# A GNN layer on a dense 8192 x 8192 adjacency matrix, one core: the kernel rebuilt without loops, with TensorE transposing one column tile in four

## The chip, the cores and the metric

One core of one Trainium2 chip. The metric is the device time of one execution in microseconds: 2129.93 us, the median of 3 runs (2127.85 to 2131.04).

## The reference

The input x is 8192 x 128, adj is 8192 x 8192, both fp32. All of adj is read; it is used once as it stands and once transposed.

```python
h = maximum(layernorm(x), 0)
deg = sum(A, axis=1); A_norm = A / where(deg > 0, deg, 1)
x + A_norm(adj) @ h @ W_in + A_norm(adj.T) @ h @ W_out
```

The sums of the rows of adj are the degrees of the first term, the sums of its columns those of the second. Both divisions and both projections are done on the 8192 x 128 results, after the large products.

## The kernel before

**Precision.** The products run in TensorE's single-pass fp32 form (fp32r). So each operand is split into a high part (a copy by ScalarE with rounding, which also sums the tile for the degrees) and a low part (the operand less its high part). Each product is three matmuls: high by high, high by low, low by high.

**Tiles.** A panel is 512 rows of adj; there are 16. In a panel the work goes by units of 128 rows by 512 columns, 64 of them. Each unit k has two sides. The row side takes a natural tile (row_tile), splits it to row_hi and row_lo, and multiplies it by hp, h of the panel's own rows, into out2 (512 columns of adj.T @ h, added to acc2 in SBUF over the panels). The column side takes a transposed tile: 128 columns of adj by the 512 rows of the panel. It is split into col_hi and col_lo and multiplied by h of those columns into out1 (adj @ h of the panel, which collects over all 64 units).

**Transposes.** Columns are taken in pairs of 512. For the even ones TensorE transposes a quarter of the columns of the tile even (every fourth column, 16 bytes apart) into the PSUM bank tr; that is the units of even k, four transposes each (line 272). For the odd ones, odd k, VectorE transposes 32 x 32 blocks (line 666) from squares: the same part of adj loaded once more, each quadrant of 32 partitions with another 128 columns, in pieces of 512 bytes. The result col_t is in SBUF, written scattered.

**Engines.** SP issues all loads of adj (lines 222, 229, 235). ScalarE makes row_hi (431) and col_hi (442) and issues small loads and stores of rows. The unit's row_lo is made by GpSimd (258) for odd k, for the first eight k, and for all of panel 0; else by VectorE (684). VectorE also makes col_lo (690), adds out2 to acc2 once per four units (590), copies h of the panel (656, 657) and finishes rows (619, 646). TensorE takes each unit's row matmuls (326 to 332) with the transposes of two units ahead between them, then its column matmuls (347 to 349).

**Order.** It is written out by hand: each engine has one stream, and semaphores join them. The rings row_hi, row_lo, col_hi and col_lo have four slots, so ScalarE can be at most four units ahead of TensorE; tr and col_t have two slots each. Panel 0 also makes h from x (layernorm on VectorE, lines 499 to 545), the last panel also projects and finishes the columns (`project_chunk`, `finish_chunk`). Panel 0 and panel 15 are written out; panels 1 to 14 are one hardware loop on each engine (`Fori`).

Of the kernel before, what the change touches and what calls it, by code (L numbers as in the profile page):

```python
# [5 lines left out]
P = 128  # L36
S = 32
LN_EPS = 1e-5


def gnn_layer_kernel(nc: bass.Bass, x: bass.AP, adj: bass.AP, w_in: bass.AP, w_out: bass.AP, out: bass.AP):
# [7 lines left out]
    Q = 4  # L49
    BW = Q * P  # L50
    PANELS = N // BW
    BLOCKS = N // BW
    PAIRS = BLOCKS // 2
    TILES = N // P
    UNITS = Q * BLOCKS
    HALF = UNITS // 2
    POOL_UNITS = HALF + Q
    PAIR = 2 * Q
    BUFS = 2
    RING = 4  # L60
    AHEAD = 2
    LAST = PANELS - 1
    X_GROUPS = [(0, 2), (2, 4), (4, 6), (6, 8), (8, 12), (12, BLOCKS)]
    assert D == P and PANELS == BLOCKS and PAIRS % BUFS == 0 and UNITS % RING == 0

    x_chunks = x.rearrange("(k p c) d -> k p (c d)", p=P, c=Q)
    out_chunks = out.rearrange("(k p c) d -> k p (c d)", p=P, c=Q)
    adj_panels = adj.rearrange("(n p c) j -> n p c j", p=P, c=Q)
    adj_squares = adj.rearrange("(n i r) j -> n r i j", i=BW // S, r=S)

    y_dram = nc.dram_tensor("y_rows", [PANELS, P, Q * D], F32, kind="Internal").ap()

    ctx = ExitStack()
    with ctx:
# [10 lines left out]
        h_hi = sb("h_hi", [P, TILES, D], F32R)  # L85
        h_lo = sb("h_lo", [P, TILES, D], F32R)
# [5 lines left out]
        rowsum = sb("rowsum", [P, Q, BLOCKS])  # L92


        even = sb("even", [P, BUFS, Q, BW])
        odd = sb("odd", [P, BUFS, Q, BW])
        squares = sb("squares", [P, BUFS, BW // S, P])
        col_t = sb("col_t", [P, 2, BW])
# [4 lines left out]
        hp_hi = sb("hp_hi", [P, Q, D], F32R)  # L103
        hp_lo = sb("hp_lo", [P, Q, D], F32R)
        chunk = sb("chunk", [P, 2, Q, D])
        rows = sb("rows", [P, Q, D])
        out1_sb = sb("out1_sb", [P, BW])
        stats = sb("stats", [P, 2 * Q, 6])
# [4 lines left out]
        newton = sb("newton", [P, 2, 2 * Q])  # L113

        row_deg, row_max, row_safe, row_rdeg = (sb(n, [P, Q]) for n in ("row_deg", "row_max", "row_safe", "row_rdeg"))
        col_deg, col_max, col_safe, col_rdeg = (sb(n, [P, 2 * Q]) for n in ("col_deg", "col_max", "col_safe", "col_rdeg"))
        x_sb = acc2[:, :].rearrange("p (t d) -> p t d", d=D)


        tr = [pb("tr0"), pb("tr1")]  # L120
        out2 = [pb("out2a"), pb("out2b")]
        out1 = pb("out1")
        proj_rows = pb("proj_rows")
        proj_cols = [pb("proj_cols0"), pb("proj_cols1")]


        x_loaded = [sem(f"x_loaded{g}") for g in range(len(X_GROUPS))]
        w_loaded = sem("w_loaded")
        even_loaded = [sem("even_loaded0"), sem("even_loaded1")]
        odd_loaded = [sem("odd_loaded0"), sem("odd_loaded1")]  # L130
# [3 lines left out]
        y_loaded = [sem("y_loaded0"), sem("y_loaded1")]  # L134
        out_stored = [sem("out_stored0"), sem("out_stored1")]
        ident_zeroed = sem("ident_zeroed")
        ident_ready = sem("ident_ready")
        last_zeroed = sem("last_zeroed")
# [5 lines left out]
        hp_copied = sem("hp_copied")  # L144
        transposed = sem("transposed")
        col_t_done = sem("col_t_done")
        row_hi_done = sem("row_hi_done")
        row_lo_dve = sem("row_lo_dve")
        row_lo_pool = sem("row_lo_pool")
# [10 lines left out]
        rowsum_read = sem("rowsum_read")  # L160

# [4 lines left out]
        def wait(eng, semaphore, value):  # L166

            if not isinstance(value, int) or value > 0:
                eng.wait_ge(semaphore, value)

        def first_panel(p):
            return isinstance(p, int) and p == 0

        def on_pool(p, k):
            return first_panel(p) or k % 2 == 1 or k < PAIR

        def row_lo_count(p, k):

            if first_panel(p):
                return k + 1
            before = sum(on_pool(None, other) == on_pool(None, k) for other in range(k))
            if on_pool(p, k):
                return UNITS + POOL_UNITS * (p - 1) + before + 1
            return (UNITS - POOL_UNITS) * (p - 1) + before + 1

        def loads_of_slot(p, m):

            return PAIRS // BUFS * p + m // BUFS + 1  # L190

        def row_tile(k):

            source = even if k % PAIR < Q else odd
            return source[:, k // PAIR % BUFS, k % Q, :]

        def col_tile(k):

            return 2 * (k // PAIR) + k % 2, k % PAIR // 2

        def tile_columns(cols, c):

            return cols.rearrange("p (i c) -> p c i", c=Q)[:, c]


        @block.sync
        def _(sp):
            def load_x(g):
                first, end = X_GROUPS[g]
                sp.dma_start(x_sb[:, Q * first:Q * end, :].rearrange("p (k c) d -> p k (c d)", c=Q),  # L210
                             x_chunks[first:end].rearrange("k p e -> p k e")).then_inc(x_loaded[g], 16)

            def load_pairs(p):

                for m in range(PAIRS):
                    slot = m % BUFS
                    before = UNITS * p + PAIR * (m - BUFS)
                    col = 2 * m * BW


                    wait(sp, col_used, before + Q + 1)
                    sp.dma_start(even[:, slot], adj_panels[p][:, :, col:col + BW]).then_inc(even_loaded[slot], 16)
                    if first_panel(p) and m == 0:
                        load_x(1)

                    wait(sp, col_used, before + PAIR - 1)
                    for a in range(Q):
                        quad = col + BW + P * a
                        sp.dma_start(squares[S * a:S * a + S, slot], adj_squares[p][:, :, quad:quad + P]
                                     ).then_inc(squares_loaded[slot], 16)  # L230
                    if first_panel(p) and m < 2:
                        load_x(m + 2)

                    wait(sp, col_used, before + PAIR)
                    sp.dma_start(odd[:, slot], adj_panels[p][:, :, col + BW:col + 2 * BW]
                                 ).then_inc(odd_loaded[slot], 16)
                    if first_panel(p) and m in (1, 2):
                        load_x(m + 3)

            load_x(0)  # L240
            load_pairs(0)
            with sp.Fori(1, PANELS) as p:
                load_pairs(p)


        @block.gpsimd
        def _(pool):
            nc.gpsimd.memset(ident[:, :], 0.0).then_inc(ident_zeroed, 1)
            pool.wait_ge(ident_zeroed, 1)
            nc.gpsimd.affine_select(out=ident[:, :], in_=ident[:, :], compare_op=ALU.not_equal, fill=1.0, base=0,  # L250
                                    pattern=[[-1, P]], channel_multiplier=1).then_inc(ident_ready, 1)

            def split_units(p):
                for k in range(UNITS):
                    if on_pool(p, k):

# [6 lines left out]
            with pool.Fori(1, PANELS) as p:  # L263
                split_units(p)
# [486 lines left out]
```

## Time and profile before

| What | Value |
|---|---|
| runs, median (lowest to highest) | 2129.93 us (2127.85 to 2131.04) |
| profiled execution, first to last instruction | 2127.5 us |
| VectorE busy | 97% |
| TensorE matmul busy | 85% |
| ScalarE busy | 64% |
| GpSimd busy | 37% |
| granted TensorE clock, mean | 0.984 of full |
| DMA moved | 424.33 MB, mean 199 GB/s |

The profiled execution's time is told only as its span; the profile shows nothing outside it. An engine's busy share is the part of the span in which it executes something. Matmuls overlap and their ends are modelled, so their pace is read from the distance of starts, not from durations.

### The profile page before, as it was taken

The numbers are of one execution on the slowest core, as the hardware profiler recorded it, in microseconds if no ns is written. First come the engines' busy times: TensorE is split into PE (matmuls) and PEld (weight loads), VectorE is DVE, ScalarE is ACT, GpSimd is POOL, SyncE is SP. The second block draws the span as 40 slices with busy tenths as digits, with TensorE's granted clock in tenths as the row PEclk, the third lists the DMA queues.
The fourth block names the chain that finished last, engine by engine and source line by source line (L and its number), as shares of the span: only waits on it lengthen the run. The fifth ranks groups of instructions, "written<-read, shape, count | busy, mean of one in ns | idle before, by whom it ended". The sixth has DMA issues, their size and how long they took to land.

```text
span 2127.5 us, 35325 instructions
## 1 busy us (share of the span) xinstructions
PE 1801.6 (85%) x8448; PEld 1503.3 (71%) x8448; DVE 2061.0 (97%) x2806; ACT 1352.5 (64%) x4152; POOL 795.4 (37%) x610
## 2 busy tenths in 40 slices
PE   5878888888888888888888888888888888888999
PEld 4667776767676776767777677777777777677888
DVE  8999999999999999999999999999999999999999
ACT  4667666666666666666666666666666666666665
POOL 3555333343433434333343433433334343333432
PEclk9899999999999999999999999999999999999999
DMA  9648768777777777776777677677777767777784
GB/s 264 175 143 216 193 193 213 194 200 200 191 199 205 199 197 192 208 204 188 204 194 205 178 218 206 188 202 190 211 198 197 207 184 203 202 202 195 216 250 155
DMA packets 416977, 424.33 MB, mean 199 GB/s; under 512 B 13408, under 2 KB 275808, under 8 KB 416864
## 3 DMA queue, kind: packets, MB, share of 16 engines
q1 hardware_dynamic: 407648, 406.90, 70.6%
q10 hardware_dynamic: 9216, 16.39, 2.2%
q14 instruction: 99, 0.81, 0.1%
q8 instruction: 14, 0.23, 0.0%
HBM read 415.11 MB, written 8.13 MB: 199 GB/s over the span
## 4 chain that ended last, share of the span: by engine, by line
DVE 38%; issue 29%; PE 19%; ACT 10%; ACTq 2%; DVEq 1%; DMA 0%; SPq 0%
DVE row_lo L684 15%; ACT col_hi L442 8%; DVE acc L590 6%; DVE col_t L666 6%; DVE col_lo L690 6%; PE tr L272 4%; PE out2a L326 3%; PE out2b L326 2%; ACT row_hi L431 2%; PE out2a L332 2%; PE out2a L329 2%; DVE chunk L537 1%; PE out2b L332 1%; PE out2b L329 1%; PE out L347 1%
## 5 line engine op out<-in xcount | busy, mean ns | idle before, releaser
L258 POOL TENSOR_TENSOR row_lo<-even,row_hi 128x512 fp32r<-128x512 f32 x302 | 398.6, 1322 | 694.7 <-ACT row_hi L431 694.6
L258 POOL TENSOR_TENSOR row_lo<-odd,row_hi 128x512 fp32r<-128x512 f32 x302 | 396.4, 1314 | 626.4 <-ACT row_hi L431 626.3
L442 ACT ACTIVATE col_hi<-tr 128x512 fp32r<-128x512 f32 x512 | 306.0, 598 | 490.8 <-PE tr L272 490.6
L666 DVE STREAM_TRANSPOSE col_t<-squares 128x512 f32<-128x512 f32 x512 | 587.5, 1147 | 3.0 <-DMA squares<-in_adj 2.6
L272 PE MATMUL tr<-ident,even 128*128 128x128 f32 x2048 | 561.1, 274 | 8.0 <-DMA even<-in_adj 8.0
L690 DVE TENSOR_TENSOR col_lo<-col_t,col_hi 128x512 fp32r<-128x512 f32 x512 | 481.3, 940 | 18.2 <-ACT col_hi L442 11.7
L347 PE MATMUL out<-col_hi,h_hi 128*128 128x512 f32 x1024 | 454.3, 444 | 29.2 <-DVE col_lo L690 29.1
L442 ACT ACTIVATE col_hi<-col_t 128x512 fp32r<-128x512 f32 x512 | 320.6, 626 | 177.9 <-DVE col_t L666 175.6
L272 PEld LDWEIGHTS tr<-ident,even 128*128 128x128 f32 x2048 | 410.4, 200 | 27.7 <-issue 8.0
L349 PE MATMUL out<-col_hi,h_lo 128*128 128x512 f32 x1024 | 409.9, 400 | 0.0
L348 PE MATMUL out<-col_lo,h_hi 128*128 128x512 f32 x1024 | 406.5, 397 | 0.0
L690 DVE TENSOR_TENSOR col_lo<-tr,col_hi 128x512 fp32r<-128x512 f32 x512 | 345.6, 675 | 35.1 <-ACT col_hi L442 35.1
L326 PE MATMUL out2a<-row_hi,hp_hi 128*128 128x512 f32 x512 | 232.3, 454 | 165.8 <-DVE row_lo L684 117.6
L431 ACT ACTIVATE row_hi<-even 128x512 fp32r<-128x512 f32 x512 | 317.1, 619 | 64.2 <-issue 62.6
L326 PE MATMUL out2b<-row_hi,hp_hi 128*128 128x512 f32 x512 | 229.1, 447 | 119.2 <-DVE row_lo L684 119.2
L431 ACT ACTIVATE row_hi<-odd 128x512 fp32r<-128x512 f32 x512 | 317.4, 620 | 6.9 <-DMA out<-chunk 6.2
L326 PEld LDWEIGHTS out2a<-row_hi,hp_hi 128*128 128x128 f32 x512 | 98.2, 192 | 221.0 <-DVE row_lo L684 126.3
L347 PEld LDWEIGHTS out<-col_hi,h_hi 128*128 128x128 f32 x1024 | 196.2, 192 | 69.3 <-DVE col_lo L690 40.7
L684 DVE TENSOR_TENSOR row_lo<-odd,row_hi 128x512 fp32r<-128x512 f32 x210 | 233.7, 1113 | 0.0
L684 DVE TENSOR_TENSOR row_lo<-even,row_hi 128x512 fp32r<-128x512 f32 x210 | 232.8, 1108 | 0.0
L332 PE MATMUL out2a<-row_hi,hp_lo 128*128 128x512 f32 x512 | 228.3, 446 | 0.0
L349 PEld LDWEIGHTS out<-col_hi,h_lo 128*128 128x128 f32 x1024 | 196.1, 191 | 45.5
(55 smaller groups left out, 2261.6 us busy)
## 6 DMA issues: line engine op xcount, KB each, us to landing
even<-in_adj SPq DMA_DIRECT2D x128, 1024.0 KB, 5.3
squares<-in_adj SPq DMA_DIRECT2D x512, 256.0 KB, 4.5
odd<-in_adj SPq DMA_DIRECT2D x128, 1024.0 KB, 7.4
rows<-in_x ACTq DMA_DIRECT2D x16, 256.0 KB, 2.8
y_rows<-rows ACTq DMA_DIRECT2D x15, 256.0 KB, 3.3
chunk<-y_rows ACTq DMA_DIRECT2D x15, 256.0 KB, 4.7
out<-chunk ACTq DMA_DIRECT2D x15, 256.0 KB, 2.7
acc<-in_x SPq DMA_DIRECT2D x4, 512.0 KB, 8.6
```

The costliest lines, as they stand in the source:

```text
L258: nc.gpsimd.tensor_tensor(row_lo[:, k % RING, :], row_tile(k), row_hi[:, k % RING, :].bitcast(F32), ALU.subtract).then_inc(row_lo_pool, 1)
L272: return nc.tensor.transpose(tr[k // 2 % 2][:, P * t:P * t + P], tile_columns(source, col_tile(k)[1]), ident[:, :])
L326: nc.tensor.matmul(o2, hp_hi[:, q, :], row_hi[:, slot, :], start=q == 0, stop=False)
L332: nc.tensor.matmul(o2, hp_lo[:, q, :], row_hi[:, slot, :], start=False, stop=q == Q - 1).then_inc(row_used, 1)
L347: nc.tensor.matmul(o1, h_hi[:, t, :], col_hi[:, slot, :], start=k == 0, stop=False)
L348: nc.tensor.matmul(o1, h_hi[:, t, :], col_lo[:, slot, :], start=False, stop=False)
L349: nc.tensor.matmul(o1, h_lo[:, t, :], col_hi[:, slot, :], start=False, stop=k == UNITS - 1).then_inc(col_used, 1)
L431: nc.scalar.activation(row_hi[:, slot, :], row_tile(k), ACT.Copy, accum_out=rowsum[:, q, b:b + 1]).then_inc(row_hi_done, 1)
L442: nc.scalar.activation(col_hi[:, slot, :], source, ACT.Copy, accum_out=colsum[:, Q * c + tile, bass.ds(p, 1)]).then_inc(col_hi_done, 1)
L666: nc.vector.transpose(col_t[:, k // 2 % 2, :].rearrange("p (t m) -> p m t", t=Q), tile).then_inc(col_t_done, 1)
L684: nc.vector.tensor_tensor(row_lo[:, slot, :], row_tile(k), row_hi[:, slot, :].bitcast(F32), ALU.subtract).then_inc(row_lo_dve, 1)
L690: nc.vector.tensor_tensor(col_lo[:, slot, :], source, col_hi[:, slot, :].bitcast(F32), ALU.subtract).then_inc(col_lo_done, 1)
```

## The change

The kernel is written anew around the same splits and products:

- All panels and units are written out; there is no hardware loop.
- Columns are taken in groups of 1024 (G = 8 tiles). TensorE transposes two of the eight tiles (units u with u % 4 == 0), VectorE the other six, from squares whose four quadrants hold 192 consecutive columns each (pieces of 768 bytes). All transposes write one of four PSUM banks, stage.
- Rows are assigned to partitions plainly ("(n q p)"), so TensorE's source is unstrided. The column tiles of VectorE come in another order of the columns; h, x, y and out are loaded and stored in this order by six DMAs per 1024 rows, four of them on 32 partitions.
- GpSimd makes every row_lo. The copies of h are replaced: h goes to DRAM in panel 0 and each panel's part is loaded to hp ahead of time.
- Two quadrants of squares are issued by SP, two by ScalarE. Loads of y and stores of out move from ScalarE to SP.
- The addition to acc2 is two instructions. In the last panel one buffer of 1024 rows (chunk) serves load, finish and store.
- PSUM: four banks stage, two out2, two out1; the projections use the out1 bank that is free.

The core of the diff (`load_squares` stands there as on SP; ScalarE's is the same with quadrants 2 and 3, called after its last unit of each group of eight. In `add_out2` the first pair `sums, bank` is 128 columns, the second 384):

```diff
+PE_TILES = 2
-        even = sb("even", [P, BUFS, Q, BW])
-        odd = sb("odd", [P, BUFS, Q, BW])
-        col_t = sb("col_t", [P, 2, BW])
+        natural = sb("natural", [P, 2, Q, CB])
+        squares = sb("squares", [P, 2, I_BLOCKS, SQ])
+        stage = [pb(f"stage{i}") for i in range(STAGES)]
...
+        def by_pe(u):
+            return u % (G // PE_TILES) == 0
...
+            def load_natural(g, s):
+                p, b = g // BLOCKS, g % BLOCKS
+                col = CB * b + BW * s
+                wait(sp, row_lo_done, G * (g - 2) + Q * s + Q)
+                wait(sp, pe_transposed, pe_count(G * (g - 2)) + PE_HALF * (s + 1))
+                sp.dma_start(natural[:, g % 2, :, BW * s:BW * s + BW],
+                             adj_panels[p][:, :, col:col + BW]).then_inc(nat_sem(g, s)[0], 16)
+            def load_squares(g):
+                p, b = g // BLOCKS, g % BLOCKS
+                wait(sp, dve_transposed, dve_count(G * (g - 1)))
+                for a in (0, 1):
+                    col = run_start(b, a)
+                    sp.dma_start(squares[S * a:S * a + S, g % 2], adj_squares[p][:, :, col:col + SQ]
+                                 ).then_inc(squares_loaded[g % 2], 16)
...
+            def store_h(b):
+                sp.wait_ge(h_done, 2 * b + 2)
+                for s in range(2):
+                    sp.dma_start(plain_rows(h_dram, b, s), plain_tiles(h_words, b, s)).then_inc(h_stored, 16)
+                for a in range(Q):
+                    sp.dma_start(run_rows(h_dram, b, a), run_tiles(h_words, b, a)).then_inc(h_stored, 16)
+            def load_hp(p):
+                sp.wait_ge(h_stored, 16 * COPIES * (p // 2 + 1))
+                wait(sp, row_used, UNITS * (p - 1))
+                sp.dma_start(hp[:, p % 2].bitcast(F32).rearrange("p q h d -> p q (h d)"),
+                             h_rows[p]).then_inc(hp_loaded[p % 2], 16)
...
+            load_block(0)
+            load_x(2)
+            load_block(1)
+            store_h(0)
+            load_hp(0)
+            load_hp(1)
...
+                    if p == LAST:
+                        if b >= 3:
+                            store_out(b - 3)
+                        if b >= 2:
+                            load_y(b - 2)
...
+            for u in range(TOTAL):
+                pool.wait_ge(row_hi_done, u + 1)
+                nc.gpsimd.tensor_tensor(row_lo[:, u % RING, :], row_tile(u), row_hi[:, u % RING, :].bitcast(F32),
+                                        ALU.subtract).then_inc(row_lo_done, 1)
...
+                transposes = ahead < TOTAL and by_pe(ahead)
+                if k == 0:
+                    pe.wait_ge(hp_loaded[p % 2], 16 * (p // 2 + 1))
...
+            for p in range(PANELS):       # ScalarE
+                    split(p, k)
+                    g = BLOCKS * p + k // G
                    if k % G == G - 1 and g + 2 < PANELS * BLOCKS:
+                        load_squares(g + 2)
...
+            def transpose_squares(u):
+                wait(dve, col_lo_done, u - STAGES + 1)
+                n = S * dve_count(kk)
+                nc.vector.transpose(stage[u % STAGES][:, :].rearrange("p (i r) -> p i r", r=S),
+                                    squares[:, slot, :, n:n + S]).then_inc(dve_transposed, 1)
+            def split(p, k):
+                if u + AHEAD < TOTAL and not by_pe(u + AHEAD):
+                    transpose_squares(u + AHEAD)
+                dve.wait_ge(col_hi_done, u + 1)
+                nc.vector.tensor_tensor(col_lo[:, slot, :], stage[u % STAGES][:, :], col_hi[:, slot, :].bitcast(F32),
+                                        ALU.subtract).then_inc(col_lo_done, 1)
+                elif q == 1 and b > 0:
+                    add_out2(p, b - 1)
+            def add_out2(p, b):
+                dve.wait_ge(row_used, UNITS * p + Q * b + Q)
+                nc.vector.tensor_tensor(sums, bank, sums, ALU.add)
+                nc.vector.tensor_tensor(sums, bank, sums, ALU.add).then_inc(acc2_added, 1)
```

## Rows read from the trace of the kernel before

**Rows 1.** The page, parts 1 and 4: busy time by engine; the chain.
```profile
PE 1801.6 (85%) x8448; PEld 1503.3 (71%) x8448; DVE 2061.0 (97%) x2806; ACT 1352.5 (64%) x4152; POOL 795.4 (37%) x610
...
DVE 38%; issue 29%; PE 19%; ACT 10%; ACTq 2%; DVEq 1%; DMA 0%; SPq 0%
```

**Rows 2.** Windows (busy us, clock, DMA share, GB/s): panels 0, 1, 15, tail.
```profile
0.00:171.00 171.00, 125.71 (x511) 97.53 (x512) 160.63 (x361) 99.99 (x296) 87.26 (x70) 0.93 0.70 196
171.00:300.40 129.40, 109.80 (x526) 91.43 (x524) 127.49 (x160) 83.70 (x257) 46.90 (x36) 1.00 0.75 205
1983.10:2118.80 135.70, 131.74 (x638) 116.66 (x637) 134.50 (x242) 83.64 (x257) 49.28 (x36) 1.00 0.75 216
2118.80:2127.50 8.70, 4.94 (x26) 4.71 (x25) 5.17 (x22) 0.60 (x1) 0.00 (x0) 0.92 0.24 90
```

**Rows 3.** Groups by line: count, busy us, mean ns, idle before.
```profile
L666 DVE STREAM_TRANSPOSE col_t<-squares 128x512 f32<-128x512 f32 x512 | 587.5, 1147 | 3.0 <-DMA squares<-in_adj 2.6 <-DVE acc L719 0.4
...
L690 DVE TENSOR_TENSOR col_lo<-col_t,col_hi 128x512 fp32r<-128x512 f32 x512 | 481.3, 940 | 18.2 <-ACT col_hi L442 11.7
...
L258 POOL TENSOR_TENSOR row_lo<-odd,row_hi 128x512 fp32r<-128x512 f32 x302 | 396.4, 1314 | 626.4 <-ACT row_hi L431 626.3
L690 DVE TENSOR_TENSOR col_lo<-tr,col_hi 128x512 fp32r<-128x512 f32 x512 | 345.6, 675 | 35.1 <-ACT col_hi L442 35.1
...
L684 DVE TENSOR_TENSOR row_lo<-odd,row_hi 128x512 fp32r<-128x512 f32 x210 | 233.7, 1113 | 0.0
...
L590 DVE TENSOR_TENSOR acc<-out2b,acc 128x512 f32<-128x512 f32 x121 | 81.9, 677 | 0.0
...
L657 DVE CAST hp_lo<-h_lo 128x128 fp32r x56 | 37.5, 669 | 0.0
...
L656 DVE CAST hp_hi<-h_hi 128x128 fp32r x56 | 24.8, 443 | 0.0
```

**Rows 4.** Timeline (start, us): GpSimd without gaps; GpSimd beside VectorE.
```profile
19.67 3.74 POOL L258 TENSOR_TENSOR row_lo<-even,row_hi 128x512 fp32r<-128x512 f32 x3 [6.04 <-ACT row_hi L431]
...
1001.98 1.28 POOL L258 TENSOR_TENSOR row_lo<-even,row_hi 128x512 fp32r<-128x512 f32 x1 [1.93 <-ACT row_hi L431]
...
1002.15 1.65 DVE L684 TENSOR_TENSOR row_lo<-even,row_hi 128x512 fp32r<-128x512 f32 x1
```

**Rows 5.** The tile squares: its DMA issues on SP, ns min/median/max.
```profile
L229 SPq DMA_DIRECT2D squares<-in_adj x512: 312/347/3088, 2.6 to 2087.4; - x171
```

**Rows 6.** Timeline of TensorE: a unit with transposes, then one without.
```profile
1007.10 0.27 PE L272 MATMUL tr<-ident,even 128*128 128x128 f32 x1
1007.12 0.48 PE L326 MATMUL out2b<-row_hi,hp_hi 128*128 128x512 f32 x1
...
1008.94 0.40 PE L326 MATMUL out2b<-row_hi,hp_hi 128*128 128x512 f32 x1
...
1010.34 0.27 PE L272 MATMUL tr<-ident,even 128*128 128x128 f32 x1
```

**Rows 7.** Timeline of TensorE in the tail: a strided and an unstrided projection.
```profile
2119.08 1.91 PE L295 MATMUL proj_cols<-w_out_sb,acc 128*128 128x128 f32 x8
2120.82 1.06 PE L286 MATMUL proj_rows<-w_in_sb,out_sb 128*128 128x128 f32 x8
```

**Rows 8.** Timeline of ScalarE at a loop head.
```profile
301.51 0.63 ACT L431 ACTIVATE row_hi<-even 128x512 fp32r<-128x512 f32 x1 [4.61 <-issue]
```

**Rows 9.** Window behind that loop head.
```profile
300.40:310.00 9.60, 6.90 (x28) 5.50 (x27) 7.16 (x11) 6.30 (x20) 6.33 (x5) 0.82 0.89 219
```

**Rows 10.** Windows of the loads (length, clock, DMA share, GB/s): even; squares; odd.
```profile
1010.50:1013.80 3.30, 1.00 0.94 308
1015.00:1020.00 5.00, 1.00 1.14 231
1020.00:1022.70 2.70, 1.00 0.97 343
```

**Rows 11.** Timeline of TensorE at the start: the first matmul that accumulates.
```profile
16.45 0.76 PE L326 MATMUL out2a<-row_hi,hp_hi 128*128 128x512 f32 x1 [7.12 <-DVE hp_lo L657]
```

More of the change, by code:

```diff
@@ L166, in wait @@
         def wait(eng, semaphore, value):
-            if not isinstance(value, int) or value > 0:
+            if value > 0:
                 eng.wait_ge(semaphore, value)
[L171 to L203, printed above, removed]
+        def by_pe(u):
+            return u % (G // PE_TILES) == 0
+        def pe_count(u):
+            return -(-u // (G // PE_TILES))
@@ L206, in _ @@
         @block.sync
         def _(sp):
[L208 to L238, printed above, removed]
@@ new lines, in load_y, with store_out @@
+            def load_y(b):
+                wait(sp, out_stored, 16 * COPIES * b)
+                sp.wait_ge(y_stored, 16 * (2 * b + 2))
+                for s in range(2):
+                    sp.dma_start(plain_tiles(chunk, 0, s), plain_rows(y_dram, b, s)).then_inc(y_loaded, 16)
+                for a in range(Q):
+                    sp.dma_start(run_tiles(chunk, 0, a), run_rows(y_dram, b, a)).then_inc(y_loaded, 16)
+            def store_out(b):
+                sp.wait_ge(cols_added, 2 * b + 2)
+                for s in range(2):
+                    sp.dma_start(plain_rows(out, b, s), plain_tiles(chunk, 0, s)).then_inc(out_stored, 16)
+                for a in range(Q):
+                    sp.dma_start(run_rows(out, b, a), run_tiles(chunk, 0, a)).then_inc(out_stored, 16)
@@ L246, in _ @@
+            for b in range(BLOCKS, BLOCKS + 3):
+                store_out(b - 3)
+                if b - 2 < BLOCKS:
+                    load_y(b - 2)
+            sp.wait_ge(out_stored, 16 * COPIES * BLOCKS)
+            sp.wait_ge(y_stored, 16 * PANELS)
         @block.gpsimd
@@ L352, in _ @@
             pe.wait_ge(ident_ready, 1)
             pe.wait_ge(w_loaded, 32)
-            wait_transpose(0, 0)
-            for t in range(Q - 1):
-                transpose(0, t)
-            transpose(0, Q - 1).then_inc(transposed, 1)
-            multiply_units(0)
-            with pe.Fori(1, LAST) as p:
-                multiply_units(p)
-            multiply_units(LAST, last=True)
-            project_chunk(BLOCKS - 2)
+            for u in range(AHEAD):
+                if by_pe(u):
+                    wait_transpose(u)
+                    for q in range(Q - 1):
+                        transpose(u, q)
+                    transpose(u, Q - 1).then_inc(pe_transposed, 1)
@@ new lines, in _ @@
+            for p in range(PANELS):
+                for k in range(UNITS):
+                    if p > 0 and k == G:
+                        project_panel(p - 1)
+                    if p == LAST and k >= G and k % G in (3, 5):
+                        c = 2 * (k // G - 1) + (k % G == 5)
+                        if c == 0:
+                            pe.wait_ge(rows_added, LAST)
+                        else:
+                            pe.wait_ge(cols_added, c)
+                        project_chunk(c, out1[1 - LAST % 2])
+                    multiply(p, k)
```

561 lines of the change are left out of this document (283 added, 278 removed).

## The prediction

> **What bounds the kernel now.** I read the page's busy line first: VectorE is busy 97% of the span, TensorE 85%, ScalarE 64%, GpSimd 37% [rows 1]. The chain that ended last says less than it seems: 38% VectorE, 29% "issue"; under it lies one queue that is never empty. Then the span cut into its stages: panel 0 with the start 171.0 us, an inner panel 129.4 us of which VectorE works 127.5, the last panel 135.7, a tail of 8.7 [rows 2]. 171.0 + 14 x 129.4 + 135.7 + 8.7 = 2127.0, so the sum over stages is the profiled span (2127.5; the median of the runs is 2129.9, so I add 2.4 at the end). An inner panel is 64 units: 2.02 us each, set by VectorE.
>
> What fills VectorE is in the groups by line [rows 3]: 512 transposes at 1147 ns, 512 subtractions col_lo from an SBUF transpose at 940 and 512 from PSUM at 675, 420 row_lo at 1.11, the additions to acc at 678, and the copies of h. The gap between 940 and 675 is a lock: a row_lo on VectorE that starts at 1002.15 while GpSimd's runs from 1001.98 for 1.28 takes 1.65 us instead of about 0.65 [rows 4]. Operations that have one operand in PSUM show no such spread.
>
> **The change, per inner panel of 64 units.**
>
> *VectorE.* From 127.5 us busy: the 28 row_lo go (28 x 1.11 = 31.1); the eight copies of h go (24.8 + 37.5 us over 14 panels = 4.4) [rows 3]; all col_lo now read a PSUM stage, so 32 of them fall from 0.94 to 0.675 (8.5). The additions to acc become two instructions, of 128 and 384 columns, per block of four units: the same columns and one more fixed cost, bounded by nothing and 0.3 us; I take 0.15, 16 x 0.15 = 2.4. The transposes go from 32 to 48. Without a new duration: 127.5 - 31.1 - 4.4 - 8.5 + 2.4 + 16 x 1.15 = 104.3 us. The duration is the unknown. The old one reads its words 16 bytes apart and scatters them; the new one reads runs of 32 words and writes 32 words in a row into PSUM. Bounds: 1.15 (nothing gained) and 0.65 (about the 0.675 of a 512-column operation without a lock). I take 0.65, since all other 512-column operations stand there and the row of 1.147 is the only one with scattered words: 104.3 - 48 x 0.5 = 80.3 us, 1.25 a unit. A write into PSUM could cost more than one into SBUF; the acc and col_lo rows touch both and are equal within 5 ns, so nothing for that.
> Beside this stands a rule of the Trainium skill, "Advanced Engine Details and Errata", SBUF Cachelines: an operand needs at least two hits on a 16-byte line to run at full rate. By it the old transposes pay and the new ones don't, which gives the 80.3; if it did not hold here the sum would be the 104.3. This trace has only the old form and so can't decide.
>
> *GpSimd* gets all 64 row_lo. Three without a gap took 3.74 us [rows 4], 1.25 each, the mean is 1.31 [rows 3]: 80 to 84 us a panel. No operation of VectorE with two SBUF operands is left in an inner panel's path except small ones, so the lock costs GpSimd nothing either.
>
> *ScalarE* keeps its two copies per unit: 83.7 us a panel [rows 2]. New on its queue are two DMA issues per eight units; an issue of a squares piece takes 0.35 us in the median [rows 5], so 16 x 0.35 = 5.6, or 89 us. Behind them wait row_hi and col_hi, then GpSimd and TensorE; with a ring of four units and 98 us of TensorE (below), that is hidden.
>
> *TensorE.* A unit without transposes starts its six matmuls within 1.40 us (1008.94 to 1010.34), one with four transposes takes 1.84 (1007.10, where its first transpose starts just ahead of the matmul at 1007.12, to 1008.94) [rows 6]. One unit of four now carries them: (1.84 + 3 x 1.40) / 4 = 1.51 us. A transpose adds 0.11 us although its source is strided; unstrided fp32 passes of 128 columns run at the same pace (eight in 1.05 us with a last one of 0.27: 0.78 / 7 = 0.11) [rows 7], so the plain source saves nothing. 64 x 1.51 + 1.05 for the projection = 97.7 us. TensorE was late on VectorE before; with VectorE at 80 and the others below 90 it is the engine that ends last.
>
> *The loops.* Unrolled, the heads of the loop go: ScalarE sat idle 4.61 us at one, and TensorE's granted clock over the next 9.6 us was 0.82 of full [rows 8, 9]. I count nothing extra, as 97.7 is without them. The unrolled streams must all be fetched; bounded by nothing and one such 4.6 us a panel. I take nothing.
>
> *DMA.* Per eight units 2.10 MB of natural blocks and 1.57 MB of squares, 3.67 MB, where there were 1.57. Blocks ran at 343 GB/s (6.1 us). The squares of 512-byte pieces ran at 231 GB/s with the DMA share above 1 [rows 10]. If bytes limit them, 1.57 MB take 6.8 us: 12.9 us per eight units, 1.61 a unit. If packets do (2048 as before, each now 768 bytes), 5.0 us: 11.1, 1.39 a unit. The middle, 1.50, lies just below TensorE, so the two will rub: I take 1.53 a unit, 99 us a panel with the projection. This is the thinnest cover in the forecast.
> The Trainium skill has a rule against the second queue, "DMA: Bandwidth & Descriptors", Rules for kernel authors: transfers to disjoint partition halves, or spread over issuing engines, don't gain bandwidth, they use the same 16 engines. By it the squares stay at their 231 GB/s and the 1.61 holds; its result is the second rival. No run yet shows two load queues together.
>
> *Start and panel 0.* The first matmul that accumulates starts at 16.45 us [rows 11]. Now it waits for hp, which comes by DMA from h stored to DRAM behind blocks 0 and 1 and x on the SP queue: 7.34 MB of two blocks of eight units and 1.57 MB of x ahead of it, 8.9 MB at 281 GB/s [rows 10], 32 us. Bounds 16 and 40, I take 32. VectorE was busy 160.6 of the 171 us [rows 2]; it loses 32 x 1.15 of transposes and gains 48 x 0.65 (-6), loses the copies (-4) and the lock on col_lo (-8): 142. It idled 10 us, and idles some 16 more at the start, as it can be only four units ahead of TensorE: 142 + 10 + 16 = 168. The stores of h load DMA as well: 170, no gain. Bounds 155 and 190.
>
> *Last panel.* 99, plus 14 projections of chunks in line with TensorE (1.91 us each when the weights were strided, 1.05 unstrided [rows 7]; the new source is unstrided: 15 us), and waits for y: one buffer serves all, six DMA issues out and six in between two uses; I take 5. 119, bounds 110 and 145. *Tail.* 8.7 before; now the last rows go to DRAM and come back before the last two chunks: two more round trips, some 9 us: 18.
>
> **Sum**: 170 + 14 x 99 + 119 + 18 = 1693, + 2.4 = 1695 us. All of it is the cut from 2.02 to 1.53 a unit in 15 panels.
>
> **Rivals.**
> 1. *The transposes keep their 1.15 us* and VectorE stays the bound: 104.3 a panel, 15 x 5.3 = 80 more, and 24 in panel 0: 1800 us. For it: no row of before shows a transpose of any other form than the one at 1147, so it may be its own rate. Against: scattered words are its one peculiarity. 0.17.
> 2. *DMA ends last.* All three stretches of the loads are 3.10 MB in 11.0 us, 281 GB/s [rows 10]; two groups of eight units need 7.34 MB, 26.1 us, 1.63 a unit, 104 a panel: +5 x 15, and some 10 in panel 0: 1780 us. For it: DMA share was 0.75 at 205 GB/s in an inner panel [rows 2], and 3.67 MB per 12.2 us is 300. Against: larger pieces, and two queues that fill two quadrants at once. 0.18.
> 3. *Slower than before: ScalarE blocks in its DMA issues.* The same issue took up to 3.09 us where SP's queue was full at the start [rows 5]. ScalarE spends 10.5 us on eight units; a group took 16.2 before. It decides from (16.2 - 10.5) / 2 = 2.9 us an issue in every group; at 3.5 us the panel is 8 x 17.5 = 140 us and the kernel 170 + 15 x 140 + 38 = 2310 us. Against: the backlog then was that of the whole start, now 1024 packets on its own queue. 0.04.
> 4. *The change doesn't do what it says*: TensorE doesn't reach its pace, since the unrolled streams stall on fetches or waits on the ring cost a little everywhere, +4.6 a panel and more: 1765 and up. 0.06.
> The forecast, TensorE or a draw of it with DMA, has 0.55; its own range is 1665 to 1730. The range to state reaches over rivals 1, 2 and 4: 1650 to 1815. Differences under 0.2% (4 us) can't be told from none: faster 0.95, same 0.01, slower 0.04.
>
> **What would show it.** Right: TensorE above 90% busy, VectorE near 65%, transposes near 0.65 us, GpSimd's mean 1.3, an inner panel of 98 to 100 us with TensorE waiting for hardly anything. Wrong in the transpose: a mean near 1.15 and VectorE at 97% again. Wrong in DMA: waits of transposes or of row_hi for squares and natural, a DMA share near 1, and with TensorE's waits a lower granted clock. Wrong in ScalarE's queue: squares issues there of 3 us. Wrong at the ends: a first accumulating matmul far from 32 us, or a last panel over 130.

## The result and the profile after

The changed kernel takes 2265.54 us (median of 4 runs, 2258.78 to 2275.57), the kernel before beside it 2130.48. The ratio is 1.0636, 95% interval 1.0601 to 1.0671: slower, where 1695 us (1650 to 1815) was forecast. The profiled execution spans 2257.0 us. In three of the variants below (a3, c3, c4) the runs spread by more than 1.5%; there the range stands in place of a ratio, and only what the whole range bears is read from it.

The page of the kernel after: busy time by engine, TensorE's granted clock and the DMA share in 40 slices, then the queues (packets, MB, share of 16 engines). It answers to [rows 1].

```profile
PE 1746.1 (77%) x7424; PEld 1366.3 (61%) x7424; DVE 1401.7 (62%) x2754; ACT 1292.0 (57%) x4167; POOL 1299.0 (58%) x1030
...
PEclk9897999889898988999999889989988988898888
DMA  9999999999999999999999999999999999999874
...
q1 hardware_dynamic: 312800, 397.65, 77.3%
q10 hardware_dynamic: 154176, 110.05, 24.6%
```

No engine is full: VectorE fell from 97% to 62%. The DMA line reads 9 nearly to the end instead, and the two queues (q1 is SP's, q10 ScalarE's) sum to over 100% of the 16 DMA engines. Stage by stage, as in [rows 2] (busy us by engine, clock, DMA share, GB/s):

```profile
0.00:221.00 221.00, 117.90 (x449) 87.50 (x449) 140.00 (x370) 98.96 (x311) 84.66 (x70) 0.89 0.93 224
...
2085.60:2238.50 152.90, 123.49 (x562) 99.42 (x563) 113.33 (x237) 80.37 (x257) 81.12 (x64) 0.88 0.76 201
2238.50:2257.00 18.50, 4.24 (x30) 3.50 (x28) 5.34 (x23) 0.60 (x1) 0.00 (x0) 0.71 0.39 100
```

Panel 0 ends at 221.0, panel 14 at 2085.6: an inner panel takes (2085.6 - 221.0) / 14 = 133.2 us, against 129.4 before and 99 forecast. That is 16.6 us for each group of eight units. The four parts are 221 + 14 x 133.2 + 152.9 + 18.5 = 2257. Of the 564 us over the forecast of 1693 for the span, 14 x (133.2 - 99) = 479 are in the inner panels.

The groups by line and form, which answer to [rows 3] (count, busy us, mean ns, idle before):

```profile
L287 POOL TENSOR_TENSOR row_lo<-natural,row_hi 128x512 fp32r<-128x512 f32 x1024 | 1298.3, 1294 | 935.9 <-ACT row_hi L445 934.5
L661 DVE TENSOR_TENSOR col_lo<-stage,col_hi 128x512 fp32r<-128x512 f32 x1024 | 688.7, 673 | 210.6 <-ACT col_hi L453 210.2
...
L650 DVE STREAM_TRANSPOSE stage<-squares 128x512 f32<-128x512 f32 x768 | 542.2, 706 | 584.0 <-DMA squares<-in_adj 584.0
```

The transposes are as cheap as hoped: 706 ns where 1147 stood. And they are what waits: 584 us for squares. The view of waits says who passes that on (us in total, times, longest us):

```profile
DVE stage L650 <- DMA squares<-in_adj: 584.0, 106, 13.7
ACT col_hi L453 <- PE stage L295: 433.9, 239, 4.1
...
PE out1a L355 <- DVE col_lo L661: 229.6, 64, 10.3
...
PE out1b L355 <- DVE col_lo L661: 179.5, 45, 11.6
```

106 waits in 128 groups: in most groups VectorE stands still once, for some 5.5 us, ScalarE's col_hi behind it, and TensorE's column matmuls behind that, 409 us in all. One such group in the timeline of VectorE (start, us), then of TensorE:

```profile
1010.07 0.67 DVE L661 TENSOR_TENSOR col_lo<-stage,col_hi 128x512 fp32r<-128x512 f32 x1
1017.00 0.73 DVE L650 STREAM_TRANSPOSE stage<-squares 128x512 f32<-128x512 f32 x1 [6.25 <-DMA squares<-in_adj]
...
1018.35 0.79 PE L355 MATMUL out1a<-col_hi,h_all 128*128 128x512 f32 x1 [4.21 <-DVE col_lo L661]
```

What the transfers do meanwhile is in windows of the same kernel. They answer to [rows 10] (the last three figures are clock, DMA share and GB/s; the first window is 1200 us of inner panels):

```profile
400.00:1600.00 1200.00, 964.96 (x4097) 755.80 (x4096) 734.01 (x1367) 713.70 (x2308) 726.75 (x576) 0.90 1.06 228
1004.00:1009.00 5.00, 5.00 (x26) 4.07 (x25) 4.82 (x10) 3.22 (x11) 3.34 (x4) 1.00 1.08 159
1009.40:1011.40 2.00, 2.00 (x10) 1.64 (x9) 1.34 (x4) 1.72 (x6) 2.00 (x3) 1.00 1.05 325
1012.00:1016.00 4.00, 2.14 (x11) 1.39 (x9) 0.00 (x0) 0.00 (x0) 0.04 (x1) 1.00 1.11 212
1018.00:1024.00 6.00, 5.02 (x11) 3.56 (x12) 5.22 (x11) 5.47 (x18) 4.70 (x4) 0.50 1.07 196
```

The DMA engines are busy nearly all the time (share 1.06 over the 1200 us), but move 228 GB/s where 300 were needed: fast in stretches, then down to 159. The last row shows a second effect: after the 4.21 us wait TensorE runs at the lower level of its clock (0.50 of 2.4 GHz) for some 6 us. DMA is busy all through that row, but not behind it. SP issues the next natural loads only at 1024.33, as each waits for GpSimd's row_lo to free its buffer (233 such waits, 1111 us in all), and DMA runs partly empty. The issue in SP's timeline, then two windows (clock, DMA share, GB/s):

```profile
1024.33 8.27 SPq L203 DMA_DIRECT2D natural<-in_adj  x2
```
```profile
1024.00:1025.00 1.00, 0.85 0.33 72
1025.00:1026.00 1.00, 1.00 0.66 132
```

So in this group the slow stretch is followed by lost transfer time too. With a mean share of 1.06 such gaps can be only a small part of the loss; no run held the clock up to price them.

### The profile page after: what moved, and what is told of

Same layout as the page of the kernel before. It is cut to its first block and busy times, and to the rows that moved or that the text cites. A ratio compares the mean times of both kernels' runs of the same rounds, so it can differ in the third digit from the quotient of the medians.

```text
span 2257.0 us, 26447 instructions
## 1 busy us (share of the span) xinstructions
PE 1746.1 (77%) x7424; PEld 1366.3 (61%) x7424; DVE 1401.7 (62%) x2754; ACT 1292.0 (57%) x4167; POOL 1299.0 (58%) x1030
## 5 line engine op out<-in xcount | busy, mean ns | idle before, releaser
L287 POOL TENSOR_TENSOR row_lo<-natural,row_hi 128x512 fp32r<-128x512 f32 x1024 | 1298.3, 1294 | 935.9 <-ACT row_hi L445 934.5
L453 ACT ACTIVATE col_hi<-stage 128x512 fp32r<-128x512 f32 x1024 | 609.4, 595 | 716.2 <-PE stage L295 433.9
L650 DVE STREAM_TRANSPOSE stage<-squares 128x512 f32<-128x512 f32 x768 | 542.2, 706 | 584.0 <-DMA squares<-in_adj 584.0
L661 DVE TENSOR_TENSOR col_lo<-stage,col_hi 128x512 fp32r<-128x512 f32 x1024 | 688.7, 673 | 210.6 <-ACT col_hi L453 210.2
L445 ACT ACTIVATE row_hi<-natural 128x512 fp32r<-128x512 f32 x1024 | 643.3, 628 | 167.8 <-issue 119.2
L355 PE MATMUL out1a<-col_hi,h_all 128*128 128x512 f32 x512 | 237.7, 464 | 229.6 <-DVE col_lo L661 229.6
L355 PE MATMUL out1b<-col_hi,h_all 128*128 128x512 f32 x512 | 232.2, 454 | 179.5 <-DVE col_lo L661 179.5
L295 PE MATMUL stage<-ident,natural 128*128 128x128 f32 x1024 | 279.0, 273 | 13.7 <-DMA w_out_sb<-in_L_gnn_W_out 13.7
L336 PE MATMUL out2a<-row_hi,hp 128*128 128x512 f32 x512 | 243.7, 476 | 45.0 <-DMA hp<-h_rows 31.7
L342 PE MATMUL out2a<-row_hi,hp 128*128 128x512 f32 x512 | 234.7, 458 | 0.0
L357 PE MATMUL out1a<-col_hi,h_all 128*128 128x512 f32 x512 | 217.0, 424 | 0.0
L336 PE MATMUL out2b<-row_hi,hp 128*128 128x512 f32 x512 | 216.1, 422 | 0.1
L357 PE MATMUL out1b<-col_hi,h_all 128*128 128x512 f32 x512 | 213.5, 417 | 0.0
L342 PE MATMUL out2b<-row_hi,hp 128*128 128x512 f32 x512 | 212.9, 416 | 0.0
## 6 DMA issues: line engine op xcount, KB each, us to landing
squares<-in_adj SPq DMA_DIRECT2D x256, 384.0 KB, 14.4
rows<-in_x ACTq DMA_DIRECT2D x16, 256.0 KB, 15.8
```

Source lines behind the costliest of these rows:

```text
L287: nc.gpsimd.tensor_tensor(row_lo[:, u % RING, :], row_tile(u), row_hi[:, u % RING, :].bitcast(F32), ALU.subtract).then_inc(row_lo_done, 1)
L295: return nc.tensor.transpose(stage[u % STAGES][:, P * q:P * q + P], natural[:, u // G % 2, q, col:col + P], ident[:, :])
L336: nc.tensor.matmul(o2, hp[:, p % 2, q, 0, :], row_hi[:, slot, :], start=q == 0, stop=False)
L342: nc.tensor.matmul(o2, hp[:, p % 2, q, 1, :], row_hi[:, slot, :], start=False, stop=q == Q - 1).then_inc(row_used, 1)
L355: nc.tensor.matmul(o1, h_all[:, t, 0, :], col_hi[:, slot, :], start=k == 0, stop=False)
L357: nc.tensor.matmul(o1, h_all[:, t, 1, :], col_hi[:, slot, :], start=False, stop=k == UNITS - 1).then_inc(col_used, 1)
```

## The experiments

Two kinds of loads share the DMA engines: *natural* (128 partitions at a time, pieces of 2 KB) and *squares* (32 partitions at a time, pieces of 768 bytes). "Period" below is the time of eight units, from the ends of panels 0 and 14 (for a1: (2012.6 - 240.0) / 14 / 8 = 15.8 us). TensorE's own period, from the rows that the prediction used, is 12.1 us with PE_TILES = 2 and 13.0 with 4; a2 and d4 below measure 12.0 and 13.0.

**First four: queue, volume, tile count, width.**

a1, all squares on SP's queue:
```diff
-                for a in (0, 1):
+                for a in range(Q):
...
-                    if k % G == G - 1 and g + 2 < PANELS * BLOCKS:
-                        load_squares(g + 2)
```


> All four quadrants of squares are issued by SP, none by ScalarE; the rest is the changed kernel (2265 us). After: DMA share near 1 all the time at 226 GB/s, stretches with only squares in flight 140 to 165 GB/s. Theory Q (two queues that hold squares at once disturb each other): the squares go back to the 231 GB/s of before, eight units then take 12.9 us of DMA, about 1780 us. Theory P (the 32 partitions a piece goes to limit it) and theory S (the 768-byte pieces limit it): 2200 to 2350 us, squares-only stretches still near 150 GB/s.

Measured: 2213.72 us, ratio 1.0394 (1.0377 to 1.0411), period 15.8 us, as theories P and S had it. The second queue costs 2%; it is not the main loss.

a2, squares loaded twice only:
```diff
             def load_squares(g):
-                wait(sp, dve_transposed, dve_count(G * (g - 1)))
+                if g > 1:
+                    return
...
-                    if k % G == G - 1 and g + 2 < PANELS * BLOCKS:
-                        load_squares(g + 2)
```


> Squares are loaded for the first two groups only; later transposes read the old contents (this leaves out 201 MB of loads and gives wrong column tiles). All theories that put the loss on the squares' DMA: 1600 to 1720 us, TensorE at 1.51 us a unit, no waits for squares, natural near 340 GB/s, granted clock near 1. Rival (the engines' coupling, or fetching of the unrolled streams, costs the time): stays over 1900 us.

Measured: 1655.05 us, ratio 0.7768 (0.7755 to 0.7781). Its windows: 1200 us of inner panels, and 3 us in which only natural is in flight.

```profile
400.00:1600.00 1200.00, 1195.42 (x5703) 973.44 (x5702) 1024.60 (x1925) 968.67 (x3176) 999.25 (x792) 1.00 0.64 188
...
1014.00:1017.00 3.00, 3.00 (x15) 2.49 (x14) 3.00 (x7) 3.00 (x11) 2.94 (x3) 1.00 0.85 304
```

TensorE is busy 1195 of 1200 us at full clock. An inner panel is (1515.3 - 170.5) / 14 = 96.1 us. So the coupling of the engines, the depth of the rings and the unrolled streams cost nothing that shows here; the loss needs the squares' loads.

a3, `PE_TILES = 4`, which also makes the pieces 512 bytes:


> PE_TILES = 4: TensorE transposes every second unit, VectorE the others; squares pieces are 512 bytes (as before the change) and 134 MB instead of 201. TensorE's bound is 1.62 us a unit, 104.7 us a panel. Theory S (768 bytes are the cause): squares at 231 GB/s again, DMA 10.6 us per eight units, TensorE ends last, about 1780 us. Theory P or Q: bytes per partition stream stay at 150 GB/s: 6.1 + 7.0 = 13.1 us per eight units, about 1830 to 1870 us; the stretches with only squares tell.

Measured: 1898.27 us (1870.48 to 1912.84), period 13.6 us, with squares waits of 136 us. Faster than both kernels, with DMA at 242 GB/s still the bound. That is far from the 1780 of theory S, and just above the 1830 to 1870 of P and Q.

a4, the same regions of adj written to 128 partitions:
```diff
-                    sp.dma_start(squares[S * a:S * a + S, g % 2], adj_squares[p][:, :, col:col + SQ]
+                    sp.dma_start(squares[:, g % 2, Q * a:Q * a + Q, :], adj_panels[p][:, :, col:col + SQ]
...
```


> Each squares DMA takes the same part of adj in 512 pieces of 768 bytes, but spreads them over 128 partitions with four pieces each instead of 32 partitions with sixteen (the tile's content is then in another order, so the column side computes something else). Theory P (32 partitions at a time): squares rise to 300 GB/s or more, DMA 11 us per eight units, 1700 to 1750 us. Theories S and Q: no change, 2200 to 2300 us.

Measured: 1694.16 us, ratio 0.7953 (0.7940 to 0.7967). The same bytes, packets and queues as the changed kernel, in its groups and windows:

```profile
L650 DVE STREAM_TRANSPOSE stage<-squares 128x512 f32<-128x512 f32 x768 | 541.4, 705 | 21.6 <-DMA squares<-in_adj 21.6
```
```profile
400.00:1600.00 1200.00, 1190.58 (x5656) 969.01 (x5655) 1015.70 (x1903) 966.13 (x3164) 996.13 (x789) 1.00 1.00 315
1532.70:1673.00 140.30, 119.22 (x574) 96.70 (x573) 111.73 (x236) 80.45 (x257) 81.38 (x65) 0.93 0.75 228
```

315 GB/s instead of 228, the wait for squares 21.6 us instead of 584, and TensorE is the bound. The width of the destination is one difference. But a4 also reads adj in another order, so four more runs were made.

**Next four: what about the narrow load is slow.**

b1, sixteen neighbouring rows for each partition: `adj.rearrange("(n r i) j -> n r i j", ...)` in place of `"(n i r) j -> n r i j"`:


> Squares still go to 32 partitions at a time in 768-byte pieces, but a partition's sixteen pieces come from sixteen rows in a row (32 KB apart) instead of rows 1 MB apart (the order of the rows on the column side is then another one). Theory D (the destination of 32 partitions is the limit): 2180 to 2320 us as changed. Rival R (the order in which adj is read is the limit; the wide variant changed that too): 1690 to 1850 us.

Measured: 2240.64 us, ratio 1.0520 (1.0457 to 1.0583). The reading order is worth about 1%.

b3, 64 partitions, eight pieces each:
```diff
+    adj_64 = adj.rearrange("(n i r) j -> n r i j", i=8, r=64)
...
+                    sp.dma_start(squares[64 * (a // 2):64 * (a // 2) + 64, g % 2, 8 * (a % 2):8 * (a % 2) + 8, :],
+                                 adj_64[p][:, :, col:col + SQ]).then_inc(squares_loaded[g % 2], 16)
```


> The same bytes and pieces, each DMA to 64 partitions with eight pieces (partitions 0 to 63 by SP, 64 to 127 by ScalarE; content in another order). Wide (128) gave 1694 us, 32 gave 2265. Theory D as a limit of the two partitions that each DMA engine then writes: halfway or better, 1700 to 1900 us. Theory D as the port rule of the Trainium skill's page SBUF - State Buffer, by which partitions 0 to 63 reach no more ports than 0 to 31: 2150 to 2300 us. Rival R (reading order): 1700 us, since neighbours are again one row apart per partition.

Measured: 2240.01 us, ratio 1.0501 (1.0478 to 1.0523). 64 partitions gain 1% on 32; 128 gain a quarter. So the time does not simply fall with the number of partitions. The Trainium skill has this as a rule, "SBUF — State Buffer", Door 1: The DMA port swizzle: partitions 0 to 31 and 0 to 63 reach the same eight of 16 ports, and only all 128 reach all. The step from 32 to 64 to 128 here agrees with it (2265, 2240, 1694 us).

b4, pieces that start at multiples of 1024 bytes (`CB * b + 256 * a` as first column):


> As the changed kernel, but each 768-byte piece starts on a multiple of 1024 bytes (columns 256a of the 1024, so other columns are loaded than the ones wanted). If the start of a piece inside its row matters (768-byte steps now start at 512, 1280, 2560 and 3328 bytes): under 2050 us. If only the destination or the length matters: 2200 to 2320 us.

Measured: 2252.28 us, ratio 1.0508 (1.0432 to 1.0585). The start of a piece is worth about 1%.

b5, pieces cut to 512 bytes (`0:P` of the 192 columns):


> As the changed kernel, but each piece is cut to its first 512 bytes (two of six column tiles' data are left out; the transposes read old tiles instead); TensorE's work is unchanged. A piece took 35 ns of an engine at 512 bytes before the change and about 83 ns at 768 after. If a packet to 32 partitions costs that much only at 768 bytes: 2048 packets in 5 us, DMA 11 us per eight units, 1690 to 1760 us. If the two queues or the layout made it slow at any length: bytes at 150 GB/s, 7.0 + 6.1 = 13.1 us per eight units, 1830 to 1900 us.

Measured: 1893.44 us, ratio 0.8872 (0.8853 to 0.8891), period (1727.3 - 196.2) / 14 / 8 = 13.7 us. Natural alone takes 5.8 us of it (2.10 MB at the 360 GB/s of e1 below), which leaves 7.9 for 1.05 MB: 133 GB/s. In the changed kernel 16.6 - 5.8 = 10.8 us are left for 1.57 MB: 146 GB/s. Both run 2048 packets of squares a group, so the cost goes with bytes, not with packets. (These two rates put the whole loss on the squares; how it is really shared stands under e1.)

**Then: order in the queue, and longer pieces.** c1 and c2 are full kernels.


> PE_TILES = 4 and all quadrants of squares issued by SP. With two queues PE_TILES = 4 took 1898 us. Theory M (squares that run beside natural loads slow them, so an order one after the other is better): natural at 360 GB/s 5.8 us, squares at 200 GB/s 5.2 us, 11.0 us per eight units, under TensorE's 13.0: about 1790 us. Rival (the narrow destination costs the same wherever it stands in the queues): 1860 to 1910 us.

Measured (c1): 1852.56 us, ratio 0.8687 (0.8673 to 0.8702); two queues (a3) took 1870 to 1913. It lies between the two expectations, near the rival's.

c2, `for a in (0, 2, 1, 3)`:


> As c1, but SP issues the quadrants in the order 0, 2, 1, 3, so that neighbours in the queue lie in different halves of the partitions. If a limit per half of the partitions is what binds and engines run ahead into the next piece: 30 to 80 us faster than c1. If the engines work off each piece together: equal to c1 within 1%.

Measured: 1835.63 us, ratio 0.8606 (0.8591 to 0.8620): 17 us (0.9%) under c1, inside the 1% of the second expectation, though clear of the noise. Its period, 13.1 us, is close to TensorE's own 13.0, so a larger gain in the transfers could hardly show here.

c3, b5's cut pieces on one queue:


> PE_TILES = 2 with pieces cut to 512 bytes (a third of the squares' data left out, as in the run with cut pieces on two queues, 1893 us) and all on SP. TensorE's bound is 12.1 us per eight units. Theory M: 11.0 us of DMA, about 1700 to 1740 us. Rival: 1860 to 1900 us.

Measured: 1844.07 us (1816.21 to 1852.44), 41 to 77 us under b5. One queue is better, but theory M's 1700 to 1740 isn't reached; the time lies under the rival's range.

c4, 1536 pieces of 1024 bytes:


> As the changed kernel with two queues and the same bytes, but in 1536 pieces of 1024 bytes per eight units instead of 2048 of 768 (twelve rows of each 32, whole 256-column stretches: other data is loaded). If bytes into 32 partitions are what counts: unchanged, 2200 to 2300 us. If each packet has its price whatever its length: three quarters of the squares' time, 2000 to 2100 us. If only a length that is no power of two is dear: below 1950 us.

Measured: 2253.75 us (2210.48 to 2276.70). The same bytes in fewer packets take about the same time, in line with b5.

**Last: is it the narrow load alone, or what stands beside it?** d1, d2 and d3 load natural for the first two groups only (`if g > 1: return` in load_natural). d1 has the two queues of the changed kernel, d2 has SP's alone, d3 has SP's alone with the quadrants in the order 0, 2, 1, 3.


> Natural blocks are loaded for the first two groups only (268 MB of loads left out, the data on both sides is stale); squares as in the changed kernel on two queues, nothing beside them. If mixing with natural loads slows the squares: 218 to 231 GB/s while they run, about 7 us per group, time about 1650 us. If 768-byte pieces into 32 partitions are slow alone: 145 GB/s, about 11 us per group, just under TensorE's 12.1, time 1650 to 1720 us. The rate in the windows tells.

> As d1 with all squares on SP's queue. If two queues with different halves help at all: d1 shows more GB/s than this one. If the destination limits by itself: the same, 130 to 150 GB/s.

> As d2 with the quadrants in the order 0, 2, 1, 3. c2 was 17 us (0.9%) faster than c1 by this order. If halves can run side by side: 10% or more above the rate of d2.

Measured: 1665.58 (ratio 0.7816, 0.7800 to 0.7831), 1678.22 (0.7875, 0.7859 to 0.7891) and 1674.29 us (0.7857, 0.7841 to 0.7872). While the squares run (windows of d1, then of d2):

```profile
1013.00:1018.00 5.00, 5.00 (x26) 4.03 (x25) 4.05 (x9) 3.94 (x14) 4.13 (x4) 1.00 1.01 261
```
```profile
1006.00:1012.00 6.00, 6.00 (x30) 4.86 (x29) 5.05 (x10) 4.94 (x19) 5.12 (x5) 1.00 1.08 225
```

Alone, 768-byte pieces into 32 partitions run at 225 GB/s on one queue, as the 231 of [rows 10], and at 261 on two, above what I expected of either. So two halves on two queues do gain something (16%) when nothing else is there. Alternating whole quadrants on one queue does not. In d3, four microseconds of squares alone:

```profile
1010.00:1011.00 1.00, 1.00 1.11 223
1011.00:1012.00 1.00, 1.00 1.11 224
1012.00:1013.00 1.00, 1.00 1.11 213
1013.00:1014.00 1.00, 1.00 1.16 235
```

The 145 GB/s is not the rate of such a load alone.

e1 keeps both kinds apart, with all squares on SP's queue in the order 0, 2, 1, 3 (the first addition stands in load_natural, the second in load_squares):
```diff
+                if g > 1 and s == 0:
+                    sp.wait_ge(squares_loaded[(g - 1) % 2], 16 * Q * ((g - 1) // 2 + 1))
...
+                if g > 1:
+                    sp.wait_ge(*nat_sem(g, 0))
+                    sp.wait_ge(*nat_sem(g, 1))
+                for a in (0, 2, 1, 3):
```


> All loads of the changed kernel, squares on one queue (order 0, 2, 1, 3), but SP waits until both natural halves have landed before it issues squares, and until the squares have landed before it issues the next natural. If mixing is what slows them: squares run at 210 to 240 GB/s in about 7 us, natural in about 6.5, with two empty gaps of 1.5 to 2 us, 16 us per eight units: 2050 to 2180 us, in spite of the gaps no slower than the 2214 of one queue. If squares are slow whenever natural loads are in the program: 145 GB/s, 11 + 6.5 + gaps = 20 us, above 2500 us.

Measured: 2534.14 us, ratio 1.1897 (1.1877 to 1.1917). By the time alone the second theory would have won (above 2500 us), but its ground is not there: the squares do not run at 145 GB/s. The period is 18.7 us because the empty gaps are longer than the 1.5 to 2 us that I took (the mean DMA share is only 0.77). The rates decided, natural first, then squares:

```profile
1003.00:1008.00 5.00, 5.00 (x30) 4.18 (x29) 5.00 (x13) 2.40 (x9) 3.71 (x3) 1.00 0.98 360
1013.00:1018.00 5.00, 2.18 (x11) 1.43 (x10) 0.00 (x0) 1.30 (x4) 2.58 (x3) 1.00 1.11 222
```

With nothing beside them, in a program that loads everything, natural has 360 GB/s and squares 222: 5.8 + 7.1 = 12.9 us of pure transfer per eight units. In flight together the same bytes take 16.6. So some 3.7 us a group, 8 x 3.7 x 15 = 444 us, is the price of having the two kinds in flight together. Starts and ends of the stretches are left out of the 12.9. With them, e1's DMA share over its period is 0.77 x 18.7 = 14.4 us, the changed kernel's 1.06 x 16.6 = 17.6: 3.2 us.

The packet records of the same traces say which kind pays (mean time of one packet and, in brackets, the median, of those that start 400 to 1600 us into the record):

| Kernel | natural, 2048 bytes | squares, 768 bytes |
|---|---|---|
| changed | 129 ns (118) | 67 ns (66) |
| e1, apart | 100 ns (84) | 57 ns (56) |
| a4, 128 partitions | 104 ns (84) | 38 ns (36) |
| a2, natural alone | 111 ns (84) | none |

A group is 1024 packets of natural and 2048 of squares on 16 engines: 8.3 + 8.6 us in the changed kernel, 6.4 + 7.3 in e1. Both kinds pay, natural 1.9 us (1.2 against a2) and squares 1.3. In a4, where the two are in flight together too, natural's packets take no longer than alone.

d4 and e2 have all squares on SP's queue and cut each of their DMAs into two of eight rows, the quadrants in the order 0, 2, 1, 3, 0, 2, 1, 3; d4 has PE_TILES = 4, e2 has 2.


> The fastest full variant so far (PE_TILES = 4, one queue, order 0, 2, 1, 3: 1836 us) with each squares DMA cut into two of eight rows each, so that the halves alternate eight times per group instead of four. If finer alternation spreads the writes: 1790 to 1825 us. Against it stand four more issues per group on SP and their fixed cost: 1840 to 1860 us.

Measured (d4): 1820.46 us, ratio 0.8542 (0.8527 to 0.8556), a full kernel and the fastest of them. In its inner panels TensorE is busy 1199 of 1200 us:

```profile
400.00:1600.00 1200.00, 1199.27 (x6012) 963.80 (x6011) 850.67 (x1575) 925.24 (x2969) 942.21 (x740) 1.00 0.98 253
```


> The changed kernel (PE_TILES = 2, 768-byte pieces) with one queue and each squares DMA cut into two of eight rows, the halves of the partitions alternating. With PE_TILES = 4 one queue, the order and the cut brought 1898 to 1820 us. The same steps here: one queue alone was 2214; I expect 2000 to 2120 us, still DMA's; under 1820 only if the narrow destination no longer costs anything.

Measured (e2): 1977.03 us, ratio 0.9278 (0.9228 to 0.9329), period (1803.6 - 224.1) / 14 / 8 = 14.1 us. The changed kernel with only the queue, the order and the size of its squares' transfers altered is 7% faster than the kernel before instead of 6% slower, at 270 GB/s in the same 1200 us window. That is below what I expected (2000 to 2120). Of the 289 us, one queue alone gives 52 (a1); how the other 237 are shared between the order and the smaller size was not tested.

## Why the prediction was wrong, step by step

- *VectorE*: right. 81.8 us busy in panel 1 (80.3 forecast), the transpose 0.706 us (0.65). The rule of the Trainium skill weighed there, "Advanced Engine Details and Errata", SBUF Cachelines, is in agreement with the step from 1.147 to 0.706; no run separated the source from the destination. The two additions take 0.27 and 0.54 us, 0.14 more than the one, where 0.15 was taken.
- *GpSimd*: right, 1.29 us each and 80.9 us a panel.
- *ScalarE*: right, 78.9 us busy without its issues (83.7 forecast); the issues of squares take 0.51 us in the median and 1.86 at most, so rival 3, the one case that ended slower, did not happen. The kernel is slower for another reason.
- *TensorE*: right, priced a little too high: with the squares left out (a2) or wide (a4) a panel takes 96.1 us against 97.7.
- *The loops*: right; a2 has no room for stalls on fetches.
- *DMA*: the step that failed. It bounded a group between 11.1 us (packets) and 12.9 (bytes), and took 1.53 a unit, 12.2. The bytes' end was the true price of the two kinds apart (e1: 12.9). But both ends added durations of stretches in which one kind ran alone [rows 10]. The queue then had idle gaps (DMA share 0.75 in an inner panel); the change fills them, so natural and squares are in flight together much of the time. That case had no row, and I let the upper end stand at the sum of the parts. Measured: 16.6 us. In the inner panels all the rest of the sum is hidden behind this term. The old bytes are misstated there too: before, a group moved 2.10 MB and 1.05 MB of squares, 3.15 MB, not 1.57; the sum does not use that figure.
- *Rival 2*, DMA ends last, had the right engine and was given 0.18. Its price was again a flat rate of separate stretches, 281 GB/s, 1.63 us a unit; the measured rate was 228 and 2.08 us. Its counterargument, "two queues that fill two quadrants at once", was wrong in sign for the whole kernel: the second queue costs 2% here (a1). The rule of the Trainium skill against it, which the prediction cited ("DMA: Bandwidth & Descriptors", Rules for kernel authors), agrees for the whole kernel (2214 us on one queue, 2266 on two); for squares alone d1 shows a gain (261 GB/s against 225).
- *Start*: 46.4 us instead of 32, beyond the bound of 40, and panel 0 ends at 221 instead of 170. In a4 the first matmul starts at 41.2 and panel 0 ends at 187.7, so 5 of the 14 us and 33 of the 51 go with the narrow loads. The rest of the late start stays unexplained: a2 starts at 44.9 too, yet ends panel 0 at 170.5.
- *Last panel*: 152.9 instead of 119. a2 has 119.5 for it, a4 140.3; a4 waits longer for chunk (29.0 us against 13.5 in a2), so the 5 us for y held only with DMA freer. *Tail*: 18.5, as forecast (18).
- That a4 lands on 1694 us, the predicted 1695, is partly luck: 187.7 + 14 x 96.1 + 140.3 + 18.6. Inner panels gave 41 us against the forecast, the ends took 40.

What stays open: by what mechanism natural and squares slow each other. Shown is that the length, start, reading order and packet count of the pieces give little or nothing and the second queue 2%, that the loss goes away at 128 partitions (a4), and that each kind has its full rate when the two are kept apart (e1). One queue, alternated quadrants and smaller DMAs together take back 2.5 of the 3.7 us (e2: 14.1 us, still over 12.9). Not tested: smaller DMAs without the alternation, the cut on two queues, and the mixture at PE_TILES = 2 with whole quadrants alternated.

## What to carry to other kernels

Price a new load at the state of the DMA engines that the change will make, not at the rate it has with gaps around it: when shares of separate transfers sum to near the period, their mixture can take 30% more than the sum. Here a load into 32 or 64 partitions was dear beside full-width loads, and made them dearer too; count its bytes, not its packets. If it can't be widened, try it on one queue in small parts that alternate between partitions 0 to 63 and 64 to 127 (here 1977 us instead of 2266), and let another engine do more of the work that it feeds (TensorE with PE_TILES = 4, with the same alternation: 1820 us).

## What the runs showed of the hardware

- The same loads at 32, 64 and 128 partitions at a time: 2265, 2240 and 1694 us. Squares alone, to both halves on two queues: 261 GB/s; on one queue 225.
- Full-width loads alone 360 GB/s, narrow alone 222, both in flight 228, where the two one after the other give 284 (3.67 MB in 12.9 us). A 2 KB packet of the full-width loads took 118 ns in the median beside narrow ones, 84 without.
- Narrow transfers on one queue, cut in two and alternating between the halves: 270 GB/s instead of 228.
- A TensorE wait of 4.2 us (1014.1 to 1018.3), behind 5 us of work without a gap, is followed by about 6 us at a granted clock of 0.50.
